# A recurrent graph layer kernel: one fp16 pair of the state for both the transposing DMA and the state matmuls, and weights as fp16 pairs scaled per gate row

**Profile.** One profiled execution on the slowest core, in us unless ns is written; L12 is line 12 of the kernel. 1 busy time (PEld: TensorE's weight loads), 2 busy tenths in 40 slices (PEclk: granted clock), 3 DMA queues, 4 the chain that ended last, 5 costly groups with the idle time before them and its releaser, 6 DMA issues.

```text
span 996.9 us, 18030 instructions
## 1 busy us (share of the span) xinstructions
PE 891.6 (89%) x5080; PEld 692.6 (69%) x5080; DVE 891.2 (89%) x1800; ACT 701.0 (70%) x1291; POOL 836.6 (84%) x683
## 2 busy tenths in 40 slices
PE   4699899988899988998889988899889998899994
PEld 4587677766777766776667766676667766677773
DVE  4689999999999998899989999899999999999886
ACT  1676668677777777777776777777668677777774
POOL 4398888898888988889988898789988898878885
PEclk9799999999999999999999999999999999999997
DMA  5212340333203332133321333113340222303331
GB/s 132 75 33 64 69 90 3 78 78 79 65 12 76 78 77 59 24 75 75 75 54 33 75 74 75 46 34 74 75 91 27 53 54 54 54 12 64 64 60 58
DMA packets 187787, 60.95 MB, mean 61 GB/s; under 512 B 136838, under 2 KB 187660, under 8 KB 187676
## 3 DMA queue, kind: packets, MB, share of 16 engines
q1 hardware_dynamic: 185856, 58.74, 27.0%
q10 hardware_dynamic: 1756, 0.86, 0.3%
q0 software_dynamic: 64, 0.07, 0.1%
HBM read 17.70 MB, written 8.39 MB: 26 GB/s over the span
## 4 chain that ended last, share of the span: by engine, by line
POOL 28%; DVE 23%; issue 21%; PE 15%; ACT 6%; DMA 3%; DVEq 2%; ACTq 0%; POOLq 0%; SPq 0%
POOL diff L836 11%; POOL diff L841 9%; DVE half L734 4%; DVE h L762 3%; DVE cand L748 3%; DVE y L662 3%; POOL rstd L819 3%; DVE cand L758 3%; POOL h_lo L829 3%; POOL xd L849 2%; DMA nat<-half 2%; ACT n_gate L591 2%; DVE agg_lo L753 2%; DVE s L653 1%; DVE deg_sum L689 1%
## 5 line engine op out<-in xcount | busy, mean ns | idle before, releaser
L836 POOL TENSOR_TENSOR diff<-h,n_gate 128x512 f32<-128x512 f32 x160 | 237.6, 1485 | 82.3 <-DVE h L762 42.9
L591 ACT ACTIVATE n_gate<-cand,miscT 128x512 f32<-128x512 f32 x160 | 115.9, 724 | 191.6 <-DVE cand L758 190.8
L841 POOL TENSOR_TENSOR diff<-diff,z_gate 128x512 f32<-128x512 f32 x160 | 225.9, 1412 | 14.0 <-ACT z_gate L550 1.8
L829 POOL TENSOR_TENSOR h_lo<-h,h_hi 128x512 fp32r<-128x512 f32 x160 | 215.3, 1346 | 24.0 <-ACT h_hi L585 20.8
L762 DVE TENSOR_TENSOR h<-n_gate,diff 128x512 f32<-128x512 f32 x160 | 158.2, 989 | 31.0 <-POOL diff L841 31.0
L748 DVE SCALAR_TENSOR_TENSOR cand<-ps_hn,miscT,r_gate 128x512 f32<-128x512 f32 x160 | 118.5, 741 | 16.4 <-ACT r_gate L555 9.8
L555 ACT ACTIVATE r_gate<-ps_r,bias_rz 128x512 f32<-128x512 f32 x160 | 108.7, 679 | 15.3 <-PE ps_r L360 15.3
L758 DVE TENSOR_TENSOR cand<-ps_in,cand 128x512 f32<-128x512 f32 x160 | 108.8, 680 | 7.0 <-PE ps_in L360 6.9
L753 DVE TENSOR_TENSOR agg_lo<-ps_agg,agg_hi 128x512 fp32r<-128x512 f32 x160 | 108.6, 679 | 5.1 <-ACT agg_hi L560 4.7
L734 DVE SCALAR_TENSOR_TENSOR half<-h,half 128x512 f16<-128x512 f32 x128 | 104.0, 813 | 7.0 <-ACT half L544 7.0
L550 ACT ACTIVATE z_gate<-ps_z,bias_rz 128x512 f32<-128x512 f32 x160 | 107.3, 670 | 2.0 <-issue 2.0
(11 more groups left out here) (121 smaller groups left out, 2420.0 us busy)
## 6 DMA issues: line engine op xcount, KB each, us to landing
adj_raw<-in_adj_dram SPq DMA_DIRECT2D x32, 256.0 KB, 2.9
x_raw<-in_x_dram SPq DMA_DIRECT2D x32, 256.0 KB, 3.3
out_dram<-w SPq DMA_DIRECT2D x32, 256.0 KB, 2.4
nat<-half SPq DMA_TRANSPOSE x128, 3.1
weight_in<-in_L_gnn_weight_dram ACTq DMA_DIRECT2D x1, 320.0 KB, 8.6
w_ih_in<-in_L_gnn_w_ih_dram ACTq DMA_DIRECT2D x1, 192.0 KB, 7.7
w_hh_in<-in_L_gnn_w_hh_dram ACTq DMA_DIRECT2D x1, 192.0 KB, 10.9
w_in<-in_L_gnn_W_dram ACTq DMA_DIRECT2D x1, 64.0 KB
```

Of the source, the lines that this page charges most:

```text
L591: nc.scalar.activation(n_gate[:, s % 2, :], cand[:], ACT.Tanh, bias=biasT[:, 2:3]).then_inc(n_done, 1)
L829: nc.gpsimd.tensor_tensor(h_lo[:, s1 % QUADS, :], h[:, s1 % QUADS, :], h_hi[:, s1 % QUADS, :].bitcast(F32), ALU.subtract)\
L836: nc.gpsimd.tensor_tensor(diff[:], h[:, (s - 1) % QUADS, :], n_gate[:, (s - 1) % 2, :], ALU.subtract).then_inc(diff_done, 1)
L841: nc.gpsimd.tensor_tensor(diff[:], diff[:], z_gate[:], ALU.mult).then_inc(zdiff_done, 1)
```

**Timings so far.**

| | before |
|---|---|
| time, median of three runs | 999.88 us (998.56 to 1000.58) |
| span of the profiled execution | 996.9 us |
| PE (TensorE matmul) busy | 891.6 us (89%) |
| PEld (TensorE weight load) busy | 692.6 us (69%) |
| DVE (VectorE) busy | 891.2 us (89%) |
| ACT (ScalarE) busy | 701.0 us (70%) |
| POOL (GpSimd) busy | 836.6 us (84%) |
| ACT h_hi<-h | 160 times, 101.7 us |
| ACT half<-h | 128 times, 80.2 us |
| DVE cand<-ps_hn,miscT,r_gate (three operands, PSUM) | 160 times, mean 741 ns |
| DVE agg_lo<-ps_agg,agg_hi (two operands, PSUM) | 160 times, mean 679 ns |

**Computes.**

```python
def _L1_gnn_ref(x, adj, mask, weight, w_ih, w_hh, b_ih, b_hh):
    def _gru_cell(m, h, w_ih, w_hh, b_ih, b_hh):
        gi = m @ w_ih.T + b_ih
        gh = h @ w_hh.T + b_hh
        i_r, i_z, i_n = jnp.split(gi, 3, axis=-1)
        h_r, h_z, h_n = jnp.split(gh, 3, axis=-1)
        r = jax.nn.sigmoid(i_r + h_r)
        z = jax.nn.sigmoid(i_z + h_z)
        n = jnp.tanh(i_n + r * h_n)
        return (1.0 - z) * n + z * h
    A = (adj != 0).astype(x.dtype)
    h = x
    for l in range(weight.shape[0]):
        m = jnp.einsum('bnd,de->bne', h, weight[l])
        agg = jnp.einsum('bij,bid->bjd', A, m)
        h = _gru_cell(agg, h, w_ih, w_hh, b_ih, b_hh)
    return h * mask[..., None]
x = _layernorm(x + _L0_gnn_ref(x, adj, L0_gnn_alpha, L0_gnn_W, L0_gnn_b), axis=-1)
x = _layernorm(x + _L1_gnn_ref(x, adj, nodemask, ...), axis=-1)
```

**Patch.** The fp32r pair of the state is gone. The fp16 pair `half` has four slots, one for each tile of the group, and is now made for the first layer of a tile too; the gate matmuls read it, and the transposing DMA reads the same. The weights, the message weights and the aggregated messages are fp16 pairs. So that these stay in range, the rows of the weights are scaled by powers of two found on VectorE during the setup, and the sigmoids and the tanh take the inverse as their scale.

```diff
-        w_hh_hi = sb("w_hh_hi", [P, GATES * P], F32R)
-        w_hh_lo = sb("w_hh_lo", [P, GATES * P], F32R)
-        msg_hi = sb("msg_hi", [P, LAYERS, GATES * P], F32R)
-        msg_lo = sb("msg_lo", [P, LAYERS, GATES * P], F32R)
+        w_hh_hi = sb("w_hh_hi", [P, GATES * P], F16)
+        w_hh_lo = sb("w_hh_lo", [P, GATES * P], F16)
+        msg_hi = sb("msg_hi", [P, LAYERS, GATES * P], F16)
+        msg_lo = sb("msg_lo", [P, LAYERS, GATES * P], F16)
...
-        h_hi = sb("h_hi", [P, QUADS, COLS], F32R)
-        h_lo = sb("h_lo", [P, QUADS, COLS], F32R)
-        half = sb("half", [P, 2, 2, COLS], F16)
+        half = sb("half", [P, QUADS, 2, COLS], F16)
         nat = sb("nat", [P, 2, 2, COLS], F16)
-        agg_hi = sb("agg_hi", [P, 2, COLS], F32R)
-        agg_lo = sb("agg_lo", [P, 2, COLS], F32R)
+        agg_hi = sb("agg_hi", [P, 2, COLS], F16)
+        agg_lo = sb("agg_lo", [P, 2, COLS], F16)
...
-                        wait(sp, half_lo_done, half_count(g, s2))
+                        wait(sp, half_lo_done, n + 3)
 
                         sp.sem_inc(turn_asked, 1)
                         sp.dma_start_transpose(
                             nat[:, s2 % 2, :, :].rearrange("p t (b f) -> p (t b) f", f=P),
-                            half[:, s2 % 2, :, :].rearrange("p t c -> p (t c)")).then_inc(nat_in[s2 % 2], 16)
+                            half[:, s2 % QUADS, :, :].rearrange("p t c -> p (t c)")).then_inc(nat_in[s2 % 2], 16)
...
-                pe.wait_ge(weights_in, 16 * 3)
-                turns = [(ps_r, g, w_ih_in[:, g, :]) for g in range(GATES)]
-                turns += [(ps_hn, g, w_hh_in[:, g, :]) for g in range(GATES)]
+                pe.wait_ge(top_rows_set, 1)
+                pe.wait_ge(misc_set, 1)
+                nc.tensor.transpose(ps_z[:, 0:P], top_rows[:], ident[:]).then_inc(top_turned, 1)
+                pe.wait_ge(weights_scaled, 2 * GATES)
+                turns = [(ps_r, g, w_ih_scaled[:, g, :]) for g in range(GATES)]
+                turns += [(ps_hn, g, w_hh_scaled[:, g, :]) for g in range(GATES)]
                 turns += [(ps_hn, GATES, weight_in[:, LAYERS - 1, :])]
                 turns += [(ps_agg, l, weight_in[:, l, :]) for l in range(LAYERS - 1)]
                 for bank, i, a in turns:
...
-                    state = (h_hi[:, q, :], h_lo[:, q, :])
+                    state = (half[:, q, 0, :], half[:, q, 1, :])
                     msgs = (agg_hi[:, s % 2, :], agg_lo[:, s % 2, :])
...
-                        wait(pe, h_hi_done, n + 1)
-                        wait(pe, h_lo_done, n + 1)
+                        wait(pe, half_hi_done, n + 1)
+                        wait(pe, half_lo_done, n + 1)
                         wait(pe, r_done, n)
                         product(ps_r, w_state(0), state, True, False)
...
-                    nc.scalar.activation(msg_hi[:, l, :], bank[:, 0:GATES * P], ACT.Copy,
-                                         scale=1.0 / MESSAGE_SCALE).then_inc(msg_hi_set, 1)
+                    nc.scalar.activation(msg_hi[:, l, :], bank[:, 0:GATES * P], ACT.Copy).then_inc(msg_hi_set, 1)
...
+                    def half_hi():
+
+                        wait(act, z_mm, n + 2 - QUADS + 1)
+                        nc.scalar.activation(half[:, q2, 0, :], h[:, q2, :], ACT.Copy,
+                                             scale=MESSAGE_SCALE).then_inc(half_hi_done, 1)
 
                     if l2 > 0 and there(s2, before, here, after):
                         wait(act, h_done, n + 2 - QUADS + 1)
-
-                        if s >= QUADS:
-                            act.wait_ge(nat_in[s % 2], nat_count(g, s))
-                        nc.scalar.activation(half[:, s2 % 2, 0, :], h[:, q2, :], ACT.Copy,
-                                             scale=MESSAGE_SCALE).then_inc(half_hi_done, 1)
+                        half_hi()
 
                     if there(s - 1, before, here, after):
                         wait(act, z_mm, n)
                         wait(act, zdiff_done, n - 1)
-                        nc.scalar.activation(z_gate[:], ps_z[:], ACT.Sigmoid, bias=bias_rz[:, 1:2]).then_inc(z_done, 1)
+                        nc.scalar.activation(z_gate[:], ps_z[:], ACT.Sigmoid, bias=bias_rz[:, 1:2],
+                                             scale=unscale[:, 1:2]).then_inc(z_done, 1)
 
                     if here:
                         wait(act, r_mm, n + 1)
                         wait(act, rh_done, n)
-                        nc.scalar.activation(r_gate[:], ps_r[:], ACT.Sigmoid, bias=bias_rz[:, 0:1]).then_inc(r_done, 1)
+                        nc.scalar.activation(r_gate[:], ps_r[:], ACT.Sigmoid, bias=bias_rz[:, 0:1],
+                                             scale=unscale[:, 0:1]).then_inc(r_done, 1)
...
-                        nc.scalar.activation(agg_hi[:, s1 % 2, :], ps_agg[:], ACT.Copy).then_inc(agg_hi_done, 1)
+                        nc.scalar.activation(agg_hi[:, s1 % 2, :], ps_agg[:], ACT.Copy,
+                                             scale=SUM_SCALE / MESSAGE_SCALE).then_inc(agg_hi_done, 1)
...
-                    if there(s2, before, here, after):
-                        if l2 == 0:
-                            wait(act, h0_done, QUADS * (g + s2 // STEPS) + q2 + 1)
-                        else:
-                            wait(act, h_done, n + 2 - QUADS + 1)
-                        nc.scalar.activation(h_hi[:, q2, :], h[:, q2, :], ACT.Copy).then_inc(h_hi_done, 1)
+                        wait(act, h0_done, QUADS * (g + s2 // STEPS) + q2 + 1)
+                        half_hi()
...
-                                             bias=biasT[:, 2:3]).then_inc(n_done, 1)
+                                             bias=biasT[:, 2:3], scale=unscale[:, 2:3]).then_inc(n_done, 1)
...
+            def scale_weights():
+
+
+                dve.wait_ge(weights_in, 16 * 3)
+                nc.vector.tensor_reduce(weight_top[:], weight_in[:].rearrange("p l e -> p (l e)"), AX_X, ALU.max,
+                                        apply_absolute_value=True).then_inc(weight_top_set, 1)
+                nc.vector.tensor_reduce(w_ih_sum[:], w_ih_in[:], AX_X, ALU.add,
+                                        apply_absolute_value=True).then_inc(w_ih_sum_set, 1)
+                dve.wait_ge(weight_top_set, 1)
+                nc.vector.tensor_copy(top_rows[:], weight_top[:].to_broadcast([P, P])).then_inc(top_rows_set, 1)
+                nc.vector.tensor_reduce(w_hh_top[:], w_hh_in[:], AX_X, ALU.max,
+                                        apply_absolute_value=True).then_inc(w_hh_top_set, 1)
+                dve.wait_ge(top_turned, 1)
+                nc.vector.reduce_max(top_all[:], ps_z[:, 0:P], axis=AX_X).then_inc(top_all_set, 1)
+                dve.wait_ge(top_all_set, 1)
+                dve.wait_ge(w_ih_sum_set, 1)
+                nc.vector.tensor_scalar(bound[:], w_ih_sum[:], top_all[:], MESSAGE_SCALE / SUM_SCALE,
+                                        ALU.mult, ALU.mult).then_inc(w_ih_top_set, 1)
+                dve.wait_ge(w_ih_top_set, 1)
+                dve.wait_ge(w_hh_top_set, 1)
+                nc.vector.tensor_tensor(bound[:], bound[:], w_hh_top[:], ALU.max).then_inc(bound_set, 1)
+                dve.wait_ge(bound_set, 1)
+                nc.vector.tensor_scalar(bound[:], bound[:], 1e-12, 1e30, ALU.max, ALU.min).then_inc(bound_kept, 1)
+                dve.wait_ge(bound_kept, 1)
+
+                nc.vector.tensor_scalar(power[:].bitcast(I32), bound[:].bitcast(I32), EXPONENT, None,
+                                        ALU.bitwise_and).then_inc(power_set, 1)
+                dve.wait_ge(power_set, 1)
+                nc.vector.tensor_scalar(inverse[:].bitcast(I32), power[:].bitcast(I32), EXPONENT, None,
+                                        ALU.bitwise_xor).then_inc(inverse_set, 1)
+                nc.vector.tensor_scalar(unscale[:], power[:], 2.0 ** -14 / MESSAGE_SCALE, None, ALU.mult)\
+                    .then_inc(unscale_set, 1)
+                dve.wait_ge(inverse_set, 1)
+                nc.vector.tensor_scalar(row_scale[:], inverse[:], 2.0 ** 13, None, ALU.mult).then_inc(row_scale_set, 1)
+                dve.wait_ge(row_scale_set, 1)
+                for g in range(GATES):
+                    nc.vector.tensor_scalar(w_hh_scaled[:, g, :], w_hh_in[:, g, :], row_scale[:, g:g + 1], None,
+                                            ALU.mult).then_inc(weights_scaled, 1)
+                    nc.vector.tensor_scalar(w_ih_scaled[:, g, :], w_ih_in[:, g, :], row_scale[:, g:g + 1],
+                                            MESSAGE_SCALE / SUM_SCALE, ALU.mult, ALU.mult).then_inc(weights_scaled, 1)
+                nc.vector.tensor_scalar(bias_hn[:], biasT[:, 5:6], row_scale[:, 2:3], MESSAGE_SCALE,
+                                        ALU.mult, ALU.mult).then_inc(bias_hn_set, 1)
+
             def turn_weights():
+                scale_weights()
                 dve.wait_ge(w_hh_hi_set, 1)
```

(87 more changed lines are left out.)

**After the run.** New time over old: 0.9627, so faster.

The kernel after takes 962.41 us (961.29 to 963.42, four runs) against 999.54 us before. The ratio is 0.9627, with a 95% interval of 0.9613 to 0.9640.

A forecast was written before the change was run, and what follows sets the result against it. No engine alone was taken to set the pace: VectorE and GpSimd in turn in light steps, TensorE at a group's turn. Terms -40 - 20 - 10 - 13 + 24 + 10 + 4 = -45 us took 999.88 us to 955 us, range 925 to 988.

The forecast's parts named there:

- Steps with little side work were said to be paced by VectorE and GpSimd, those at the turn of a group by TensorE: Main loop: no engine alone sets the pace; VectorE and GpSimd alternate in light steps, TensorE paces the turn of a group.
- 40 us off VectorE's update of h, and 20 us off its wait: VectorE's update of h: no longer meeting h_lo takes 40 us off; its 31.0 us wait for GpSimd loses 20 us.
- 32 more low halves at about 0.75 us, 24 us: VectorE: 32 more low halves of the state at about 0.75 us each add 24 us.
- their time should fall a little: VectorE's fp16 low halves: their average excess of 0.13 us over 0.68 us should fall only a little.
- ScalarE's and GpSimd's slack and the dropped wait for the transpose should take about 13 us more: ScalarE and GpSimd: their slack, with the dropped wait for the transpose, takes about 13 us more off.
- 0.01 us for a matmul, 29 us of TensorE, 10 us on the path: TensorE's fp16 matmuls: 0.01 us saved on each of 18 x 160 gives 29 us, perhaps a third on the path, 10 us.
- agg_lo becomes a three-operand operation, 10 us: VectorE's low half of the aggregated messages: 741 against 679 ns, 0.06 us x 160, adds 10 us.
- Setup, 4 us: Setup: the chain that scales the weight rows adds some 4 us.

**Why the prediction was right in its time and partly wrong in its terms.**

The prediction gave 955 us, from -45 us, and the time is 962.41 us, -37.1 us, inside the range of 925 to 988 us. It was right about the direction and the main cause. Several terms were mis-sized. Both the gains and the costs were larger than it said, and the errors cancelled for the most part, so it is partly luck that the total came within 8 us.

**The main cause.** GpSimd's low half of the state, 1.35 us in every step, is what the change did well to remove. Left out by itself from the kernel before, whose products then read the high part twice, it brought 76 us (923.08 us); put back into the kernel after, as a subtraction of the same size whose result nothing reads, it cost 54 us and made the kernel slower than before (1016.77 us). The second gain is the fp16 operands, 25 us by themselves (974.38 us). Both together brought 89 us (909.48 us). The change ended 53 us above that. The 53 us are a net figure: the kernel after also drops ScalarE's separate high half (`h_hi`, 101.7 us), which that run kept, and no run measured what this saved.

**Steps with little side work were said to be paced by VectorE and GpSimd, those at the turn of a group by TensorE: borne out for the first, only in part for the second.** GpSimd's share of the chain of waits fell from 28% to 2%. All of the gain lies in the steps away from the turn, which fell from 6.0 to 5.5 us each (89.9 and 82.3 us for fifteen); the five at the turn rose from 30.0 to 31.6 us. TensorE did not pace the turn alone: there, the low half left out by itself took 2.1 us off, and fp16 operands by themselves 1.3 us.

**"40 us off VectorE's update of h, and 20 us off its wait": right, somewhat small.** The update fell from 989 to 680 ns, 49 us, and the wait from 31.0 to 0.7 us. In the kernel before, 63 of the 160 updates ran long, 1.46 us on average, and 62 of them started while h_lo was running; the other 97 took 0.69 us at most. The reason given was right too: once h_lo is gone, GpSimd's next large operation waits for the update, so the two no longer meet. The whole step was undersized, because the 76 us also hold shorter small VectorE operations: the scale of the degree (128x4) fell from 1032 to 502 ns when h_lo alone was left out. Its group before, and in that run:

```profile
L693 DVE TENSOR_SCALAR deg<-deg_sum,alpha_col 128x4 f32<-128x4 f32 x32 | 33.0, 1032 | 1.6
L690 DVE TENSOR_SCALAR deg<-deg_sum,alpha_col 128x4 f32<-128x4 f32 x32 | 16.1, 502 | 1.6
```

**"32 more low halves at about 0.75 us, 24 us" and "their time should fall a little": wrong.** All low halves together rose by 46.8 us, from 104.0 us for 128 to 150.8 us for 160. The 128 old ones stayed near 0.82 us; the 32 new ones took 1.43 us each, 45.6 us. The mistake was to price the new operations at close to the rate of undisturbed ones and to take no account of where in the program they stand. At the turn of a group they stood ahead of the last residual in VectorE's program, TensorE's next transposes waited for that residual, and a product that VectorE needs stood behind the transposes. One such low half took 1.76 us beside GpSimd. With the same operations one step later the kernel took 948.49 us, 13.9 us less: they then took 0.91 us each, and TensorE's wait before the transposes fell from 20.2 to 4.5 us. How much of the 13.9 us is the shorter operations and how much the shorter waits was not isolated.

**"ScalarE's and GpSimd's slack and the dropped wait for the transpose should take about 13 us more": not isolated, and a cost was left out.** No run measured these 13 us by themselves. The prediction did not price the scale, which went from a constant to a column of a tile. The two sigmoids and the tanh each took 87 to 90 ns longer, 43 us of ScalarE in all, which used up a good part of the 101.7 us of `h_hi` saved. With a constant scale the kernel took 946.50 us, so 15.9 us of it were on the path. The Trainium skill has this price, in "ScalarE: Activation LUTs", section "What ACT_TABLE_LOAD costs": each pointer operand of one column adds about 93 ns to an activation. The trace agrees, with 87 to 90 ns.

**"0.01 us for a matmul, 29 us of TensorE, 10 us on the path": too small.** The 0.06 us of a quarter-width matmul is rounded too coarsely to tell 0.216 from 0.232 us, the mean time from start to start in fp16 and in fp32r. The saving is 0.016 us for a matmul instead of 0.01. PE's busy time fell by 53 us, and fp16 by itself brought 25 us.

**"agg_lo becomes a three-operand operation, 10 us": wrong.** The low half of the aggregated messages took 679 ns in both kernels. The comparison used the 741 ns of another three-operand operation, which adds a bias and multiplies by a tile of the gate in SBUF.

**"Setup, 4 us": the right kind, somewhat small.** The first r_gate starts at 52.9 us instead of 46.9 us, 6 us later. The delay is there in full before the first layer starts: the first matmul of the message weights, in the kernel before and after, is

```profile
30.41 0.81 PE L352 MATMUL ps_z<-w_ihT,weightT 128*128 128x384 f32 x2
36.39 0.81 PE L379 MATMUL ps_z<-w_ihT,weightT 128*128 128x384 f32 x2
```

TensorE had waited 4.05 us for VectorE's `top_rows` and 2.96 us for its scaled weights by then.

**The balance.** Of the 53 us between 909.48 us (both savings alone) and 962.41 us, 15.9 us are the column as scale, 13.9 us the place of the added low halves, and 6 us, by the start times and not by a run, the setup. The other 17 us were not isolated. By the step times, they lie at the turn of a group: there, even with the low half moved, five steps take 29.1 us against 26.8 us, and VectorE is busy for 27.8 us of them against 24.5 us. The added low halves' own time is the likely cause, but no run left them out. Nor was it tested that these terms add up.

**What to carry to other kernels.**

Work on GpSimd also costs VectorE time (here 79 us beside 215 us of its own): look in the timeline for VectorE operations that are 2 to 3 times as long beside it as elsewhere, and price its removal by all of them, small ones too. When work is added to an in-order engine, ask what stands right behind it in the program and who waits for that; moving the same work by one step may take the cost away. Price every operand that turns from a constant into a column, even on an engine that is 30% idle, if another engine waits for its result.

**What the runs showed of the hardware that was not expected.**

- VectorE's operations with two SBUF inputs and GpSimd's do not share time but wait for each other. The same update of h took 0.68 us alone and 1.76 us when it started 0.08 us behind h_lo, and it then ended 0.55 us after h_lo did. In another step the update started first, at 157.86 us, and kept its 0.68 us; h_lo, 0.09 us behind it, took 1.75 us instead of about 1.3 (timeline below). The Trainium skill, "SBUF — State Buffer", section "Who interferes with whom", says that a VectorE instruction with two SBUF inputs contends with a GpSimd instruction that reads SBUF, and that the one that comes second waits. For the update of h the trace agrees. The 128x4 scale of the degree, with one tensor input, had a mean of 1032 ns in the kernel before and 375 ns in the one after. Alone it took 0.23 us; one that started 0.18 us into a GpSimd operation took 0.88 us and ended 0.03 us after it. So tiny operations are held up too. VectorE operations with one input in PSUM kept their time in all kernels (cand 741 and 742 ns, agg_lo 679 and 679 ns), which also agrees.

```profile
157.86 0.68 DVE L762 TENSOR_TENSOR h<-n_gate,diff 128x512 f32<-128x512 f32 x1
...
157.95 1.75 POOL L829 TENSOR_TENSOR h_lo<-h,h_hi 128x512 fp32r<-128x512 f32 x1 [0.56 <-ACT h_hi L585]
```

- A full-width matmul starts every 0.216 us with fp16 operands and every 0.232 us with fp32r ones, and a weight load takes 98 instead of 188 ns. Both loads are shorter than the time between two matmuls and overlap them, and no run shows what the shorter load brought by itself.
- TensorE's granted clock was low in the setup of both kernels, so in the kernel before too it was full only from the third slice of forty on. It was 0.50, that is 1.2 GHz, from 36.0 to 46.3 us before and from 44.4 to 51.2 us after, and 1.00, or 2.4 GHz, around these. In the kernel before, TensorE had been idle since 33.8 us when it fell. In the kernel after it had been idle from 39.8 to 43.1 us and again since 43.7 us. In both it waited for VectorE's `msg_lo` first. The low stretch is shorter in the kernel after, and the 6 us of the setup were already lost at 36.4 us, so the clock does not explain them. It also fell once in the middle of the kernel after, at a turn. TensorE was busy for 3.9 us of the 8 us from 610 to 618 us, and from there to 621.3 us, busy throughout, it had a clock of 0.51. The views by windows (stretch, length, busy us and instructions of PE, PEld, DVE, ACT and POOL, granted clock, DMA share, GB/s), the first of the kernel before and the others of the kernel after:

```profile
36.00:46.30 10.30, 7.34 (x29) 5.21 (x30) 4.28 (x17) 9.16 (x20) 3.78 (x5) 0.50 0.01 2
```

```profile
44.40:51.20 6.80, 5.12 (x20) 2.68 (x21) 3.44 (x6) 6.74 (x16) 1.10 (x2) 0.50 0.01 2
618.00:621.30 3.30, 3.30 (x16) 1.78 (x15) 0.75 (x1) 0.90 (x2) 1.26 (x1) 0.51 0.01 2
```
